# Context products of high probabilities with high and low values side by side, and five small pieces

**Profiler page.** The page is one execution under the profiler, slowest core; times in us unless marked ns, Lnnn a source line. Parts: engine busy times, 40 slices in busy tenths (PEclk is TensorE's granted clock), DMA queues, the critical chain, the costliest instruction groups (busy, mean ns, idle before and its releaser), DMA issues.

```text
span 234.8 us, 8459 instructions; the slowest of 8 cores (233.2 to 234.8 us)
## 1 busy us (share of the span) xinstructions
PE 226.1 (96%) x3046; PEld 167.9 (71%) x3046; DVE 174.6 (74%) x317; ACT 146.8 (63%) x223; POOL 173.9 (74%) x139
## 2 busy tenths in 40 slices
PE   6988999999999999999999999999999999999995
PEld 6922456666666755666676566788899989889994
DVE  3779659778888788888888889974568758857433
ACT  2376575685676656766856757477635477576771
POOL 6479789997576878497684968896992875866672
PEclk9999999999999999999999999999999999999999
DMA  4976634535507333560710340000000000000000
GB/s 110 259 211 157 159 92 115 181 75 130 181 3 186 83 119 85 119 178 6 179 25 4 95 111 3 0 3 3 3 3 3 4 3 3 0 3 28 3 3 22
DMA packets 11063, 17.32 MB, mean 74 GB/s; under 512 B 2040, under 2 KB 6160, under 8 KB 11024
## 3 DMA queue, kind: packets, MB, share of 16 engines
q1 hardware_dynamic: 10896, 16.77, 27.2%
q10 hardware_dynamic: 128, 0.02, 0.0%
HBM read 7.06 MB, written 0.26 MB: 31 GB/s over the span
## 4 chain that ended last, share of the span: by engine, by line
PE 87%; SPq 2%; issue 2%; ACT 2%; DVE 2%; DMA 2%; ACTq 0%; DVEq 0%; POOL 0%; POOLq 0%
PE psum L549 12%; PE psum L545 11%; PE psum L511 10%; PE psum L588 6%; PE psum L586 6%; PE psum L590 6%; PE psum L487 4%; PE psum L756 3%; PE psum L732 3%; PE psum L757 3%; PE psum L758 3%; PE psum L736 3%; PE psum L733 3%; PE psum L473 2%; PE psum L479 2%
## 5 line engine op out<-in xcount | busy, mean ns | idle before, releaser
L1039 POOL TENSOR_TENSOR probs_lo<-probs 128x1024 f16<-128x1024 f32 x48 | 97.0, 2032 | 31.1 <-ACT probs L886 30.0
L1125 DVE TENSOR_REDUCE mcol<-psum 128x1 f32<-128x1024 f32 x64 | 77.4, 1220 | 11.8 <-PE psum L511 11.5
L886 ACT ACTIVATE probs<-psum 128x1024 f32<-128x1024 f32 x64 | 65.5, 1025 | 31.1 <-PE psum L545 27.3
L586 PE MATMUL psum<-v_ext,probs 128*128 128x65 f16 x512 | 53.7, 192 | 0.0
L588 PE MATMUL psum<-v_ext,probs 128*128 128x64 f16 x512 | 53.7, 195 | 0.0
L590 PE MATMUL psum<-v_ext,probs_lo 128*128 128x65 f16 x512 | 53.5, 191 | 0.0
L586 PEld LDWEIGHTS psum<-v_ext,probs 128*128 128x128 bf16 x512 | 47.8, 97 | 5.7
L588 PEld LDWEIGHTS psum<-v_ext,probs 128*128 128x128 bf16 x512 | 47.6, 97 | 5.5
L590 PEld LDWEIGHTS psum<-v_ext,probs_lo 128*128 128x128 f16 x512 | 47.6, 99 | 0.0
L549 PE MATMUL psum<-q_both,k_stack 128*128 128x512 f16 (+1 forms) x160 | 38.1, 336 | 0.7 <-DMA k_one<-k_nat 0.7
L1057 POOL TENSOR_TENSOR h_lo<-h 128x256 f16<-128x256 f32 x48 | 30.7, 652 | 10.5 <-ACT h L924 9.7
(11 more groups left out here) (124 smaller groups left out, 427.5 us busy)
## 6 DMA issues: line engine op xcount, KB each, us to landing
stage<-late SPq DMA_DIRECT2D x9, 512.0 KB, 5.5
k_stack<-k_nat SPq DMA_DIRECT2D x32, 128.0 KB, 2.4
q_both<-q_nat SPq DMA_DIRECT2D x16, 128.0 KB, 2.5
k_one<-k_nat SPq DMA_DIRECT2D x16, 128.0 KB, 2.4
stage<-w_rest SPq DMA_DIRECT2D x3, 384.0 KB, 7.3
q_both<-q_nat SPq DMA_DIRECT2D x16, 64.0 KB, 2.0
xb<-x SPq DMA_DIRECT2D x2, 256.0 KB, 3.3
stage<-w_first SPq DMA_DIRECT2D x3, 128.0 KB, 4.8
```

Of the source, the lines that this page charges most:

```text
L586: pe.matmul(o, ph, v[:, 0:HEAD + 1], start=(kt == 0 and t == 0), stop=False, skip_group_check=True)
L886: nc.scalar.activation(probs[:, g % RING, :], unit_banks(("scores", g)).rearrange("p a b -> p (a b)"), ACT.Exp, scale=SCALE).then_inc(s_ex ...
L1039: nc.gpsimd.tensor_tensor(probs_lo[:, g % RING, :], p, high_half(p), ALU.subtract).then_inc(s_lop, 1)
L1125: nc.vector.reduce_max(mcol[:, pair % 2, h, t:t + 1], unit_banks(("max", m)), AX.XY).then_inc(s_red, 1)
```

**Timings so far.**

- time, 3 runs: median 235.98 us (235.45 to 265.3)
- profiled execution: 236.34 us, span 234.8 us on the slowest core, 233.2 to 234.8 us over the cores
- TensorE (PE) busy: 226.1 us, 96%
- VectorE (DVE) busy: 174.6 us, 74%; 25.06 of the 30 us from 60 to 90
- GpSimd (POOL) busy: 173.9 us, 74%
- ScalarE (ACT) busy: 146.8 us, 63%
- chain that ended last: PE 87%, DVE 2%, ACT 2%, DMA 2%
- waits of PE, the whole list: 1.9, 0.9, 0.7, 0.6, 0.5, 0.3, 0.3, 0.3 us

**Task.**

```python
x = x + attn(layernorm(x))      # 4 x 1024 x 128; 16 heads of 64
x = x + moe(layernorm(x))       # 8 experts 128 -> 512 -> 128, the best 2 of them weighted

# attention
q, k, v = (einsum('bsd,dhk->bshk', x, W) + b for W, b in ((Wq, bq), (Wk, bk), (Wv, bv)))
attn = softmax(einsum('bqhk,bshk->bhqs', q, k) / 8)
ctx = einsum('bhqs,bshk->bqhk', attn, v)
y = x + einsum('bqhk,hkd->bqd', ctx, Wo) + bo
# then a layernorm of y with gamma and beta
```

**Change tried.** For the first six pairs, three of a key tile's four query tiles take high probabilities times high values, ones and low values as one product of 129 columns, where there were two of 65 and 64 columns into the same place. The fourth keeps the two, since 3 x 129 + 65 columns fill the bank. `close_context` then adds the low part of each of the three tiles, one instruction each. The five pieces: a transposed context one step later; three maximum tiles that use the stacked operands; one low half of the hidden layer on GpSimd, not VectorE; `x2_full(1)` one unit later on ScalarE; and the last expert's sum in two banks, added tile by tile.

```diff
@@ through_bank7
-            8: ("ctx", SPLIT, 0), 11: CTX_BEHIND, 16: ("ctx", SPLIT, 1)}.get(g - SPLIT * STEPS)
+            9: ("ctx", SPLIT, 0), 11: CTX_BEHIND, 16: ("ctx", SPLIT, 1)}.get(g - SPLIT * STEPS)
...
-NATURAL = set(range(NATURAL_MAX)) | set(range(8, 12))
+NATURAL = set(range(NATURAL_MAX)) | {8}
...
 def hidden_low_by_vector(u):
-    return u % 4 == 3
+    return u % 4 == 3 and u != 15
+
+def expert_bank(ge, t):
+    return 5 if ge == 2 * EXPERTS - 1 and t == HT - 1 else 3 + ge % 2
@@ context
-                        o = psum[:, bank, t * (HEAD + 1):(t + 1) * (HEAD + 1)]
-                        pe.matmul(o, ph, v[:, 0:HEAD + 1], start=(kt == 0 and t == 0), stop=False,
-                                  skip_group_check=True)
-                        pe.matmul(o[:, 0:HEAD], ph, v[:, HEAD + 1:V1], start=False, stop=False,
-                                  skip_group_check=True)
+                        first = kt == 0 and t == 0
+                        if pair < SPLIT:
+                            o = psum[:, bank, t * V1:t * V1 + HEAD + 1]
+                        else:
+                            o = psum[:, bank, t * (HEAD + 1):(t + 1) * (HEAD + 1)]
+                        if pair < SPLIT and t < SIDE_BY_SIDE:
+
+                            pe.matmul(psum[:, bank, t * V1:(t + 1) * V1], ph, v[:, 0:V1], start=first, stop=False,
+                                      skip_group_check=True)
+                        else:
+                            pe.matmul(o, ph, v[:, 0:HEAD + 1], start=first, stop=False, skip_group_check=True)
+                            pe.matmul(o[:, 0:HEAD], ph, v[:, HEAD + 1:V1], start=False, stop=False,
+                                      skip_group_check=True)
                         ins = pe.matmul(o, probs_lo[:, g % RING, c], v[:, 0:HEAD + 1], start=False,
                                         stop=(kt == KT - 1), skip_group_check=True)
@@ second_product
+                last = ge == 2 * EXPERTS - 1
+                if last:
+                    pe.wait_ge(s_y, 2)
                 for t in range(HT):
-                    o = psum[:, 3 + ge % 2, t * P:(t + 1) * P]
+                    o = psum[:, expert_bank(ge, t), t * P:(t + 1) * P]
...
+                    if u == SLOTS - 1 and t == 0:
+                        ins.then_inc(s_w2_first, 1)
@@ scalar_program
                 if u == X2_B:
                     x2_high(1)
+                if u == X2_B + 1:
                     x2_full(1)
@@ close_context
+                high = nc.vector.tensor_tensor(ctx[:, pair % 2, t0:t0 + nt, h * HEAD:(h + 1) * HEAD], ps[:, :, 0:HEAD],
+                                               rden[:, n % 2, 0:nt].unsqueeze(2).to_broadcast([P, nt, HEAD]), ALU.mult)
+                if pair >= SPLIT:
+                    high.then_inc(s_ctx, 1)
+                    return
+                high.then_inc(s_ctx_high, 1)
+                dve.wait_ge(s_ctx_high, n + 1)
+                for t in range(SIDE_BY_SIDE):
+                    c = ctx[:, pair % 2, t, h * HEAD:(h + 1) * HEAD]
+                    ins = nc.vector.scalar_tensor_tensor(c, ps[:, t, HEAD + 1:V1], rden[:, n % 2, t:t + 1], c,
+                                                         ALU.mult, ALU.add)
+                ins.then_inc(s_ctx, 1)
@@ add_expert
+                    if last:
+                        dve.wait_ge(*((s_w2_first, 1) if t == 0 else (s_w2, FC * (ge + 1))))
...
+                    if last:
+                        ins.then_inc(s_last, 1)
```

More of the change, by code:

```diff
@@ L70 @@
 CLOSE_BANK = [6] * (2 * SPLIT) + [6, 5] * 3 + [6, 4]
+SIDE_BY_SIDE = QT - 1
 FIRST_USE = {}
@@ L273, in build_program @@
                                                                  "routing_stack_ready"))
+        s_w2_first, s_last = sem("last_product_first_tile"), sem("last_expert_added")
+        s_ctx_high = sem("context_high_ready")
         s_ident0, s_ident, s_half = sem("ident_cleared"), sem("ident_ready"), sem("neg_half_ready")
@@ L450, in sync_program @@
             for a in range(2):
-                sp.wait_ge(s_cb, EXPERTS * (a + 1))
+                if a == 0:
+                    sp.wait_ge(s_cb, EXPERTS)
+                else:
+                    sp.wait_ge(s_last, HT)
                 sp.dma_start(out[:, HT * a:HT * (a + 1), :], xb[:, HT * a:HT * (a + 1), :]).then_inc(s_out[a], 16)
@@ L752, in second_product @@
                 hh = high_half(h32[:, u % HBUF, :])
+                last = ge == 2 * EXPERTS - 1
+                if last:
+                    pe.wait_ge(s_y, 2)
                 for t in range(HT):
-                    o = psum[:, 3 + ge % 2, t * P:(t + 1) * P]
+                    o = psum[:, expert_bank(ge, t), t * P:(t + 1) * P]
                     r = slice(t * P, (t + 1) * P)
-                    pe.matmul(o, hh[:, r], wh, start=(c == 0 and t == 0), stop=False, skip_group_check=True)
+                    pe.matmul(o, hh[:, r], wh, start=(c == 0 and (t == 0 or last)), stop=False, skip_group_check=True)
                     pe.matmul(o, hh[:, r], wl, start=False, stop=False, skip_group_check=True)
@@ L1137, in close_context @@
                 dve.wait_ge(s_pv, g + 1)
-                ps = psum[:, CLOSE_BANK[n], 0:nt * (HEAD + 1)].rearrange("p (t k) -> p t k", t=nt)
+                bank = CLOSE_BANK[n]
+                if pair < SPLIT:
+                    ps = psum[:, bank:bank + 2, :].rearrange("p b k -> p (b k)")[:, 0:nt * V1].rearrange(
+                        "p (t k) -> p t k", t=nt)
+                else:
+                    ps = psum[:, bank, 0:nt * (HEAD + 1)].rearrange("p (t k) -> p t k", t=nt)
                 if h == 0 and pair >= 2:
@@ L1144, in close_context @@
                 t0 = q0 // P
-                nc.vector.tensor_tensor(ctx[:, pair % 2, t0:t0 + nt, h * HEAD:(h + 1) * HEAD], ps[:, :, 0:HEAD],
-                                        rden[:, n % 2, 0:nt].unsqueeze(2).to_broadcast([P, nt, HEAD]),
-                                        ALU.mult).then_inc(s_ctx, 1)
+                high = nc.vector.tensor_tensor(ctx[:, pair % 2, t0:t0 + nt, h * HEAD:(h + 1) * HEAD], ps[:, :, 0:HEAD],
[10 more added lines that the diff above has]
+                ins.then_inc(s_ctx, 1)
             def probs_low(g):
@@ L1290, in add_expert @@
                 a, e = divmod(ge, EXPERTS)
-                dve.wait_ge(s_w2, FC * (ge + 1))
+                last = ge == 2 * EXPERTS - 1
+                if not last:
+                    dve.wait_ge(s_w2, FC * (ge + 1))
                 if ge > 0:
@@ L1299, in add_expert @@
                     q = HT * a + t
-                    ins = nc.vector.scalar_tensor_tensor(xb[:, q, :], psum[:, 3 + ge % 2, t * P:(t + 1) * P],
+                    if last:
+                        dve.wait_ge(*((s_w2_first, 1) if t == 0 else (s_w2, FC * (ge + 1))))
+                    ins = nc.vector.scalar_tensor_tensor(xb[:, q, :], psum[:, expert_bank(ge, t), t * P:(t + 1) * P],
                                                          rt[:, q, e:e + 1], xb[:, q, :], ALU.mult, ALU.add)
-                ins.then_inc(s_cb, 1)
+                    if last:
+                        ins.then_inc(s_last, 1)
+                if not last:
+                    ins.then_inc(s_cb, 1)
             def hidden_low(u):
```

**Outcome.** The kernel now needs 2.1% more time.

The changed kernel takes 241.12 us (240.33 to 241.48, 6 runs) against 235.79 us for the kernel before: a ratio of 1.021, 95% interval 1.0192 to 1.0228. It is slower by 5.3 us, and the prediction of 235.7 us, at most 238.7, was wrong. The profiled execution took 240.33 us; its cores span 237.9 to 238.5 us, before 233.2 to 234.8, all at a granted clock of 0.998 or more.

The account below looks back on a forecast made before the run. TensorE, busy 96% of the span, was taken to bound the attention stage. 236.0 less 1.6 (merged products) and 1.0 (pieces), plus 2.3 (closings), gave 235.7 us, range 233.0 to 238.7.

Parts of the forecast that it names:

- where it would hurt: Behind a closing VectorE runs reciprocal, context, maximum, low half back to back; the next projection into bank 7 follows 0.33 us later.
- The length: Three dependent 64-column VectorE additions at each of 12 closings, 0.2 us each, with the new semaphore about 0.7 us.
- what a closing would cost TensorE: Each closing should hold TensorE by 0.2 to 0.4 us; 12 closings give 2 to 3 us back.
- slack of 0.33 us: At bank 7, from the low half of v ending at 103.86 to the next projection's start at 104.19: 0.33 us.
- absorbed by TensorE's own idle moments: Some of each closing's 0.2 to 0.4 us hold disappears in TensorE's idle moments, leaving 2 to 3 us for 12.
- The strongest opposite case: Longer closings also delay next step's maxima and low halves, stalling TensorE 0.7 us each: about 241.8 us; over 2% slower, chance 0.06.
- the gains of the wide product: On TensorE, a pair of 31 + 31 ns context matmuls becomes about 56 ns; 288 merges save 1.6 us.
- the last expert's split: At the end, saves one 0.35 us addition before the store; with perhaps 0.6 us from moved pieces, 1 us together.

Follow-up runs that it names:

- the run with these long additions: The kernel before, with three unused 64-column additions into a spare tile behind each of the first twelve closings, after bank 6's release: 291.54 us, ratio 1.237.

**Why the prediction was wrong.**

**The main cause.** The three additions that each closing gained on VectorE cost the time. Without them, all else of the change left in place, the kernel took 234.0 us (2.1 less than the kernel before on that chip), with them 241.1 (5.3 more). And work of the same length, put behind the same twelve closings of the kernel before with nothing else changed, gave a loss of the same size: a maximum that nobody uses moved VectorE's next maximum by 0.79 us and lengthened the stretch that holds the twelve closings by 6.5 us; the additions move it by 0.77 us and lengthen that stretch by 6.7 us.

**Right: where it would hurt.** The prediction saw VectorE run reciprocal, context, maximum and low half back to back behind a closing, with TensorE due to reuse bank 7 (projections and transposed contexts, in turn) right after. The trace of the changed kernel lists ten new waits of TensorE for low halves in bank 7. The length was also right: 0.7 us a closing was forecast, 0.77 us was measured (1.11 us from multiplication to maximum, where 0.34 were).

**Wrong: what a closing would cost TensorE.** This is the step that failed: the prediction let a closing hold TensorE by "0.2 to 0.4 us" behind a slack of 0.33 us, and took some of it as "absorbed by TensorE's own idle moments", which left 2 to 3 us for twelve. It is 0.56 us a closing, 6.7 us for twelve. Two errors add up. The slack of 0.33 us was read from the end of the low half (103.86) to the start of the projection (104.19) in the kernel before. But in the changed kernel the projection, which waits for it, starts 0.14 us after that end; its chain of waits has the hand-over as a piece of its own:

```profile
105.02 0.69 DVE v_ext L1132
105.71 0.14 issue
105.85 0.38 PE psum L483
```

So 0.33 - 0.14 = 0.19 us was usable at this closing, and the means over the twelve agree in three kernels: added less stalled time is 0.21 us with three additions, 0.23 with one, 0.24 with the unused maximum. And there was nothing to absorb the rest. TensorE's matmuls in this stage follow each other without a gap, as the prediction itself said two paragraphs earlier; a stalled engine that has no idle time never catches up. Without that relief the prediction's own figures give 12 x (0.7 - 0.33) = 4.4 us, not the 2.3 us of its sum: the relief is about 2.1 us of the miss, the slack 1.7 us (12 x 0.14). The strongest opposite case, a full stall of 0.7 us a closing and 241.8 us, was close to what happened, in part by luck: its stall was too long (0.56 measured) and its gains were too high (2.6 us, where 2.1 were measured). Its chance of 0.06 was far too low.

**Wrong in size: the gains of the wide product.** 1.6 us were forecast, 6 ns for each of 288 merges. In the timeline a merge saves 5 ns (0.74 to 0.71 us for a step's context, six merges), 1.4 us for all 288. The kernel without additions gained 0.9 us over the stretch with the closings and 0.45 us in time (234.45 with the five pieces alone, 234.0 with the products as well); what took the rest is not shown. The five pieces brought 1.7 us where 1 us was forecast; the last expert's split shows 0.25 us of it, between TensorE's last matmul and the issue of the store.

**Bank 7 is not the only gate.** With the low half taken ahead of the maximum the waits for bank 7 vanish, but the time stays at 1.0174 times before (1.0118 to 1.0231), and the cores at full clock span 238.8 us where those of the change span 238.4: TensorE then waits for the maximum that empties the scores' PSUM unit. That maximum was late in part because VectorE, with the low half first, sat idle until ScalarE had written the high half (0.57 us at one closing). VectorE is not out of time on the whole: over one pair of the changed kernel, from 85.22 to 106.50 us, it is busy 18.38 us of 21.28. What fails is the burst behind a closing.

**What stays open.** In the changed kernel the closing also holds bank 6, where each head's context is summed, for longer, and TensorE starts the next head's first product late behind eleven of the twelve closings, 2.2 us of the loss by the starts of its matmuls. The unused maximum cost as much with bank 6 released as before, so this wait most likely takes the place of one at bank 7 and does not add to it; a run with bank 6 alone released earlier would show it, and there is none. Whether the additions could be placed elsewhere in the step, where no gate suffers, was not tried.

**What to carry to other kernels.**

When an engine that sets the time runs without a gap, price what a change adds to the engine that feeds it at full length, less only the slack of the tightest hand-over, and subtract the latency of the hand-over from that slack first. A mean idle share (VectorE has 14% over a pair of the changed kernel) is no slack: ask what stands right behind the new work and when its consumer comes. A saving that trades many cheap matmul starts (5 ns each here) for a few small VectorE instructions (0.2 us each, plus 0.18 us where one reads the result of the one before) needs some forty merges per instruction (0.2 us over 5 ns) to pay when both are on the path; this one had eight, one for each key tile.

**What the runs showed of the hardware that was not expected.**

- Additions of 64 columns on VectorE took 277 ns with one operand in PSUM, and 270 to 2161 ns, 1183 in the mean, with both in SBUF. The long ones run beside a GpSimd instruction. At one closing the first of three took 1.56 us, and the other two, which start as GpSimd's instruction ends (70.67 + 1.89), 0.47 us together:

```profile
70.67 1.89 POOL L1040 TENSOR_TENSOR probs_lo<-probs 128x1024 f16<-128x1024 f32 x1 [0.81 <-ACT probs L887]
71.01 2.02 DVE L1154 SCALAR_TENSOR_TENSOR spare<-ctx,rden 128x64 f32<-128x64 f32 x3
72.57 0.47 DVE spare L1154 x2
```

  The Trainium skill, "SBUF — State Buffer", section "Who interferes with whom", says that a VectorE instruction with two SBUF inputs contends with a GpSimd instruction that reads SBUF, and that one with at most one SBUF input, outside certain modes, does not. The traces agree: beside GpSimd's work the additions with one operand in PSUM kept to 277 ns, and the unused maximum, with one operand in SBUF, kept to 686 ns for 512 elements at all twelve closings.
- In the run with these long additions, TensorE's granted clock fell after its stalls. Busy time and clock of that kernel, by stretch (the columns are TensorE, its weight loads, VectorE, ScalarE, GpSimd, then the clock):

```profile
41.20:45.50 4.30, 1.83 (x23) 0.89 (x20) 4.30 (x6) 0.93 (x1) 4.16 (x4) 1.00 0.75 248
45.50:50.00 4.50, 4.50 (x40) 2.64 (x39) 1.69 (x3) 1.98 (x3) 2.46 (x2) 0.62 0.00 0
```

  After a stretch with 1.83 us of work in 4.30 the clock is 0.62 in the mean, between its two levels of 1.2 and 2.4 GHz, and a step's context, 0.74 us at the full clock, took 1.32 us (46.59 to 47.91). This added to that run's loss; in the changed kernel the stalls were short and the mean clock of every core stayed at 0.999 or more.
- The saving of a merge was 5 ns. The Trainium skill, "TensorE: Matmul & The Clock Gate", section "Wait — 56ns, not 53.3ns?", gives a fixed cost of about 2.5 ns for a matmul at the full clock. A merge drops one matmul, so by that rule it would save 2.5 ns; the rows here show twice that.
